# Scores of chunk 1 in the values' bank, experts chosen four pieces later, their exponential and the counts at later places

## The chip, the cores and the metric

The kernel runs on one core of a Trainium2 chip. Its time is the device time of one execution in microseconds (us); several executions are timed, and the median is given. One more execution is recorded by the hardware profiler, and all rows below come from that one.

## The reference

The input is 32 images of 3x224x224 and 32 texts of 77 tokens of 192 numbers.

1. Each image is cut into 16x16 patches, each patch becomes a row of 192 numbers (a product with a 768x192 matrix), and 256 rows are picked along a Hilbert curve. With the text rows this gives 333 tokens of 192 numbers per image, `h`.
2. `h += attention(layernorm(h))`. The attention has no softmax over tokens: a depthwise convolution of width 9 and a 16x16 product per head give a key, key times query gives `ca`, a small product of `ca` per head gives 9 scores per token and head (12 heads, 108 scores), and a softmax over the 9 scores weights a window of 9 neighbouring value rows.
3. `h += experts(layernorm(h))`. Each token goes to the 2 best of 8 experts, by logits `layernorm(h) @ Wg`. An expert takes a limited number of tokens, in the order of the tokens, so a running count per expert decides on each token's slot. An expert is `(x W1a * silu(x W1b)) W2`, and its result is added to the token's row with a weight.

```
dw = conv(q, width 9);  pw = per-head 16x16 product of dw + bias;  ca = pw * q
w  = softmax over 9 of (ca @ ak + bias);   v = q @ pt + bias
out[l] = sum over k of w[l, k] * v[l + k - 4]
```

## The kernel before

There are two stages. The first one (steps 1 and 2, the choice of experts, and the writing of each token's row to the slots of its experts) takes up to some 735 us of the trace, the experts' stage the rest. The change touches the first stage alone.

The first stage has a loop of 8 iterations, `it`. An iteration handles two pairs of images, p = 2 it and p + 1, on TensorE (PE), ScalarE (ACT) and VectorE (DVE), and the order on each engine is written out by hand; semaphores alone tie the engines together.

- **PE** does for each pair three convolutions (`conv`, L1231, 27 matmuls each), each followed by the values of one chunk of tokens (`values`, L1244 and L1249; the three chunks have 128, 128 and 77 tokens), then the patch matrix of a later pair (`patch`, L1201), the transposes of the next pair (`transposes`, L1217) and the scores of the three chunks (`scores`, L1262 and L1264). `values` write into the PSUM bank `bankV`, `scores` into `bankN`. `bankN` also holds, in other columns, the router's logits (`logits` and `route`, L1280 to L1296, spread between the matmuls of the second pair) and the counts of `counts_before` (L1305, L1306).
- **ACT** copies the results out of PSUM: `scores_out` (L588, L590) copies each chunk of scores into the row buffer and signals `kern_evac`. It also does the sums of the layer norms (`moments`, `slice_moments`), the norms, and small exponentials, `gate_exponential` among them (L646).
- **DVE** does `attend` (L775: key times query, needed by `scores`), `patches_out` (L765: adds the patch bias, waits until the row buffer has been stored), `low_tiles` (L784), the softmax over 9 in two halves (`softmax_top`, from L803, and `softmax_end`), and the weighted sums over the window of a group of four images. These sums are cut into pieces, one instruction each (L821 a product, L839 an addition), and `part(n)` does the next n of them. `top_two` (L872 to L901) picks the experts of a group; L872 reads the logits, L895 writes the difference that `gate_exponential` takes, L900 the counts that `counts_before` takes. `offsets` (L907) and `places` (from L916) turn counts into slots in the next iteration.
- **SP** issues transfers in one queue: `store` of a pair's rows to HBM (L319, L321) behind the last `kern_evac` of the pair, `load_txt` (L310) behind that store's landing, `load_window` (L333 to L348), which brings the rows of a group back in another layout behind the same landing, and images (L304). `softmax_top` of iteration it + 1 waits for `load_window(it, 1)`.
- Three pairs of transfers (`fill`, issued by ACT in iterations 1 and 2) write empty rows into the experts' slots, 3.4 MB per transfer.

In an iteration with a router (it > 1) three edges matter here. `scores(p + 1, 0)` waits for `lg_read`, the signal that this iteration's L872 has read the logits out of `bankN`. ACT runs `gate_exponential` just before `scores_out(p + 1)`, so that copy starts behind `top_two`. And each chunk's scores wait for the copy of the chunk before, as they share one bank:

```python
pe.wait_ge(ca_done, 3 * p + 3)
wait(pe, kern_evac, 3 * p + c)
if c == 0 and p > 3:
    if p % 2:
        pe.wait_ge(lg_read, p // 2 - 1)
```

Of the kernel before, what the change touches and what calls it, by code (L numbers as in the profile page):

```python
# [9 lines left out]
TI, TT, D = CURVE * CURVE, 77, 192  # L10
L = TI + TT
KC = CIN * PATCH * PATCH // 128
H, IPG, K = 12, 16, 9
# [48 lines left out]
def build(nc, x, txt, wpatch, tokb, dw, pw, pwb, akA, akB, ptA, ptB, ptb, wg, wgpair, W1, W2,  # L62
# [19 lines left out]
    with top:  # L82
# [63 lines left out]
        with st:  # L146
# [80 lines left out]
            bankV = pb("bankV")  # L227
            bankN = pb("bankN")
            LG, CN = 256, 448

# [263 lines left out]
            def _(act):  # L494
# [86 lines left out]
                def scores_out(p):  # L581
                    u = p % 2
                    for c in range(3):
                        act.wait_ge(kern_ready, 3 * p + c + 1)
                        if c == 0:
                            wait(act, row_stored[u], 64 * (p // 2))
                        T = CT[c]
                        nc.scalar.mul(rowb[u][0:T, c, :, 2 * D:2 * D + HA * K],  # L588
                                      bankN[0:T, 0:2 * HA * K].rearrange("p (m k) -> p m k", m=2), 1 / CSCALE)
                        nc.scalar.mul(rowb[u][0:T, c, :, 2 * D + HA * K:ROW],  # L590
                                      bankN[0:T, 2 * HA * K:2 * H * K].rearrange("p (m k) -> p m k", m=2), 1 / CSCALE)\
                          .then_inc(kern_evac, 1)
# [58 lines left out]
                for it in range(NG):  # L651
# [57 lines left out]
                    if not last(p + 1):  # L709
                        tiles_out(p + 2)  # L710
                    if it > 1:
                        gate_exponential(it - 2)
                    scores_out(p + 1)
                    if it > 1:
                        high_parts(it - 2, 1)
                slice_moments(NG - 2, 0)
                normalise_slice(NG - 2, 0)
# [30 lines left out]
            def _(dve):  # L748
# [362 lines left out]
                for it in range(NG):  # L1111
# [33 lines left out]
                    part(8)  # L1145
                    attend(p + 1, 2)
                    if it > 1:
                        top_two(h)
                    part(6 if it > 1 else 10)
                    if not last(p + 1):  # L1150
# [40 lines left out]
            def _(pe):  # L1191
# [47 lines left out]
                def values(p, c):  # L1239
                    u = p % 2  # L1240
                    pe.wait_ge(qT_done, 3 * p + 3)
                    wait(pe, v_evac, 3 * p + c)
                    T, lo = CT[c], PAD + 128 * c
                    T_.matmul(bankV[0:T, 0:2 * D], pick[:, 0:T], bias16[:, 0:2 * D], start=True, stop=False)  # L1244
# [8 lines left out]
                def scores(p, c):  # L1253
                    u = p % 2
                    pe.wait_ge(ca_done, 3 * p + 3)
                    wait(pe, kern_evac, 3 * p + c)
                    if c == 0 and p > 3:
                        if p % 2:
                            pe.wait_ge(lg_read, p // 2 - 1)
                        wait(pe, pre_read, p // 2 - 2)  # L1260
                    T, n = CT[c], HA * K
                    T_.matmul(bankN[0:T, 0:2 * H * K], pick[:, 0:T], bias16[:, 2 * D:NBIAS], start=True, stop=False)  # L1262
                    for t in range(3):
                        mm = T_.matmul(bankN[0:T, t * n:(t + 1) * n], ca[u][:, t, 128 * c:128 * c + T],  # L1264
                                       (akB_sb if t == 2 else akA_sb)[:, :], start=False, stop=(t == 2))
                    mm.then_inc(kern_ready, 1)
# [50 lines left out]
                for it in range(NG):  # L1317
                    p, h = 2 * it, it - 2
                    router = logits(h, p + 1) if it > 1 else None
                    for t in range(3):  # L1320
                        conv(p, t)
                        values(p, t)
                    if p + 2 < NPAIR:
                        patch(p + 2)
# [13 lines left out]
                    for c in range(3):  # L1338
                        scores(p + 1, c)
                    if it > 1:  # L1340
                        counts_before(h)
# [357 lines left out]
```

## Time and profile before

| what | value |
| --- | --- |
| median of 3 executions | 1358.54 us |
| lowest and highest | 1356.96 and 1359.58 us |
| profiled execution | 1353.73 us |
| its span, first to last instruction | 1351.9 us |
| granted TensorE clock over the span | 0.901 |
| busy share of the span | PE 84%, DVE 71%, ACT 47%, POOL 47% |

The page cuts the span into 40 slices of 33.8 us and shows the busy share of each in tenths (9 is 90% or more):

```profile
PE   5899778889899898753650399999999999999995
DVE  5115935999999999989777186666666666666663
PEclk9899888899988998765865699999999999999998
```

A wait is idle time of an engine, put down to what ended it ("<-"). SPq and ACTq are queues' instructions that issue a transfer, and a transfer's landing is the time until its last byte has arrived.

### The profile page before, as it was taken

How to read it: one execution, taken by the hardware profiler on the slowest of the kernel's cores; microseconds unless marked ns; L12 is line 12 of the kernel's file. 1: busy time of each engine (PE TensorE's matmuls, PEld its weight loads, DVE VectorE, ACT ScalarE, POOL GpSimd, SP SyncE). 2: the span in 40 equal slices, each digit the busy share in tenths (PEclk: the TensorE clock that was granted, in tenths of full speed). 3: DMA queues.
4: the chain of work that ended last, by engine and by line, in shares of the span. 5: the costliest groups of instructions: out<-in, count | busy, mean ns of one | idle time of the engine just before them, and what ended most of it. 6: DMA issues, size and time to landing. Idle time of an engine off the chain costs nothing. (4 is left out here: it accounts for less than half of the span.)

```text
span 1351.9 us, 30872 instructions
## 1 busy us (share of the span) xinstructions
PE 1134.1 (84%) x9328; PEld 967.1 (72%) x9328; DVE 954.0 (71%) x2069; ACT 631.6 (47%) x1993; POOL 634.6 (47%) x509
## 2 busy tenths in 40 slices
PE   5899778889899898753650399999999999999995
PEld 5677566677777677542340289999999999999995
DVE  5115935999999999989777186666666666666663
ACT  2444455666666666633231254444444444444442
POOL 1000112265655656455776355555545555555544
PEclk9899888899988998765865699999999999999998
DMA  9069999565757564639321544454445464544442
GB/s 323 10 170 307 296 300 293 144 191 147 224 145 222 140 192 128 151 114 283 107 59 54 132 70 65 60 69 60 65 61 70 56 67 64 63 60 66 66 62 31
DMA packets 210855, 175.37 MB, mean 130 GB/s; under 512 B 118088, under 2 KB 194166, under 8 KB 210704
## 3 DMA queue, kind: packets, MB, share of 16 engines
q1 hardware_dynamic: 166592, 114.66, 35.2%
q0 software_dynamic: 34000, 33.80, 15.4%
q10 hardware_dynamic: 10112, 24.94, 5.0%
q8 instruction: 89, 1.46, 0.4%
q14 instruction: 62, 0.51, 0.1%
HBM read 69.44 MB, written 87.89 MB: 116 GB/s over the span
## 5 line engine op out<-in xcount | busy, mean ns | idle before, releaser
L1467 POOL DMA_INDIRECT out<-yb,meta x175 | 284.9, 1628 | 286.3 <-DMA out<-yb,meta 195.0
L1494 ACT ACTIVATE silu<-bankG 128x256 f32<-128x256 f32 (+1 forms) x368 | 136.6, 372 | 278.6 <-PE bankG L1576 278.1
L139 POOL DMA_INDIRECT expert_inputs<-slot_rows,slots x176 | 219.6, 1247 | 67.3 <-issue 60.0
L1536 DVE TENSOR_TENSOR hidden<-silu,bankU 128x256 f32<-128x256 f32 (+1 forms) x368 | 149.7, 407 | 121.0 <-PE bankU L1576 61.8
L1231 PE MATMUL bankK<-normedT,conv_w 128*128 128x333 f16 x1296 | 224.6, 334 | 9.6 <-DVE conv_attn L775 5.1
L1231 PEld LDWEIGHTS bankK<-normedT,conv_w 128*128 128x128 f16 x1296 | 137.7, 108 | 81.4 <-DVE normedT L784 5.6
L1589 PE MATMUL bankY<-expert_weights,hidden_high 128*128 x700 | 172.3, 246 | 0.5 <-DVE hidden_low L1530 0.5
L1590 PE MATMUL bankY<-expert_weights,hidden_high 128*128 x700 | 172.4, 246 | 0.0
L821 DVE TENSOR_TENSOR prod<-window_values,kb 128x960 f32<-128x960 f32 (+1 forms) x135 | 169.3, 1260 | 4.3
L1591 PE MATMUL bankY<-expert_weights,hidden_low 128*128 x700 | 172.2, 246 | 0.0
L839 DVE TENSOR_TENSOR hidden_group<-hidden_group,prod 128x960 f32<-128x960 f32 (+1 forms) x135 | 168.5, 1248 | 0.5
L1490 ACT CAST hidden_high<-hidden 128x256 f16<-128x256 f32 (+1 forms) x368 | 143.0, 389 | 50.9 <-DVE hidden L1536 49.9
L1530 DVE TENSOR_TENSOR hidden_low<-hidden,hidden_high 128x256 f16<-128x256 f32 (+1 forms) x368 | 150.0, 408 | 14.0 <-ACT hidden_high L1490 1.5
L1201 PE MATMUL bankH<-wp_sb,patches 128*128 128x192 f32 x768 | 138.1, 338 | 10.2 <-DMA tokb_sb<-in_tokb 10.2
L1572 PE MATMUL bankG<-xeT,expert_weights 128*128 128x256 f16 (+1 forms) x368 | 98.9, 269 | 52.1 <-DMA xeT<-expert_inputs 50.1
L1201 PEld LDWEIGHTS bankH<-wp_sb,patches 128*128 128x128 f32 x768 | 130.2, 197 | 10.2 <-DMA tokb_sb<-in_tokb 10.2
L1511 DVE TENSOR_SCALAR yb<-bankY,slot_weight 128x192 f32<-128x192 f32 x175 | 65.4, 412 | 60.0 <-PE bankY L1591 60.0
L1576 PE MATMUL bankG<-xeT,expert_weights 128*128 128x256 f16 (+1 forms) x368 | 98.8, 269 | 0.1
L1575 PE MATMUL bankU<-xeT,expert_weights 128*128 128x256 f16 (+1 forms) x368 | 98.8, 269 | 0.0
L1576 PE MATMUL bankU<-xeT,expert_weights 128*128 128x256 f16 (+1 forms) x368 | 98.8, 269 | 0.0
L1572 PE MATMUL bankU<-xeT,expert_weights 128*128 128x256 f16 (+1 forms) x368 | 98.8, 269 | 0.0
L1574 PE MATMUL bankU<-xeT,expert_weights 128*128 128x256 f16 (+1 forms) x368 | 98.8, 268 | 0.0
(207 smaller groups left out, 2385.7 us busy)
## 6 DMA issues: line engine op xcount, KB each, us to landing
patches<-in_x SPq DMA_DIRECT2D x16, 1536.0 KB, 8.8
expert_inputs<-slot_rows ACTq DMA_DIRECT2D x6, 3430.0 KB, 20.9
token_rows<-rowbuf SPq DMA_DIRECT2D x32, 492.0 KB
window_values<-token_rows SPq DMA_DIRECT2D x32, 264.0 KB, 5.7
hidden_group<-token_rows SPq DMA_DIRECT2D x32, 264.0 KB, 6.8
window_values<-token_rows SPq DMA_DIRECT2D x32, 192.0 KB, 6.1
kb<-token_rows SPq DMA_DIRECT2D x32, 148.5 KB, 5.1
token_rows<-rowbuf SPq DMA_DIRECT2D x32, 148.0 KB
```

What stands on the lines that cost most here:

```text
L139: nc.gpsimd.indirect_dma_start(out=xslots[:, :], out_offset=bass.IndirectOffsetOnAxis(ap=idx[g % 2][:, k, r:r + 1], axis=0), in_=xrow[g % ...
L821: return V.tensor_tensor(to[:, 0:(hi - lo) * D].rearrange("p (a d) -> p a d", d=IPG), vx[g % 2][:, (lo + k) * D:(hi + k) * D].rearrange("p ...
L839: added[k] = done(V.tensor_tensor(acc, acc, prod[k % 2][:, 0:(hi - lo) * D], ALU.add))
L1201: mm = T_.matmul(bankH[c][:, m * D:(m + 1) * D], xb[u][:, m, kc * TI + c * 128:kc * TI + c * 128 + 128], wp_sb[:, kc, :], start=(kc == 0), ...
L1231: mm = T_.matmul(bankK[(u + t) % 2][:, 0:L], conv_w[:, t // 2, part_, k, :], qT[u][:, half, t, k:k + L], start=(n == 0), stop=(n == 3 * K ...
L1467: nc.gpsimd.indirect_dma_start(out=out[:, :], out_offset=bass.IndirectOffsetOnAxis(ap=to, axis=0), in_=yb[v][:, c, :] if real else yb[v][0 ...
L1530: V.tensor_tensor(hl[v][:, j, 0:s], hf[j % 2][:, 0:s], hh[v][:, j, 0:s], ALU.subtract)\
L1572: T_.matmul(o, w(0, lo), high, start=True, stop=False)
L1576: T_.matmul(o, w(1, F1 + lo), both, start=False, stop=True).then_inc(ready, 1)
L1589: T_.matmul(o, hh[v][:, j, cs], w(0, j), start=(j == 0), stop=False)
L1590: T_.matmul(o, hh[v][:, j, cs], w(1, j), start=False, stop=False)
L1591: mm = T_.matmul(o, hl[v][:, j, cs], w(0, j), start=False, stop=(j == NJ - 1))
```

## The change

- `bankS = [bankN, bankV, bankN]`: the scores of chunk 1 go to `bankV`. The scores of chunk 1 no longer wait for the copy of chunk 0, but for the copy of the pair's last values (done earlier). Those of chunk 2 wait for the copy of chunk 0 only. The next pair's first `values` wait for the copy of chunk 1's scores.
- In the iteration's last stretch on DVE, `top_two` stands behind four more pieces of the window sums; the number of pieces is the same in all.
- ACT runs `gate_exponential` behind `scores_out(p + 1)` and behind the copy of `high_parts`.
- PE runs `counts_before` of a group not at the end of the iteration but in the next one, behind the first `conv` and `values`. In the last iteration it also stands at the end.
- The wait on `lg_read` is left as it is.

```diff
+            bankS = [bankN, bankV, bankN]
...
-                                      bankN[0:T, 0:2 * HA * K].rearrange("p (m k) -> p m k", m=2), 1 / CSCALE)
+                                      bankS[c][0:T, 0:2 * HA * K].rearrange("p (m k) -> p m k", m=2), 1 / CSCALE)
...
-                    if it > 1:
-                        gate_exponential(it - 2)
                     scores_out(p + 1)
                     if it > 1:
                         high_parts(it - 2, 1)
+                        gate_exponential(it - 2)
...
                     attend(p + 1, 2)
+                    part(4)
                     if it > 1:
                         top_two(h)
-                    part(6 if it > 1 else 10)
+                    part(2 if it > 1 else 6)
...
                     wait(pe, v_evac, 3 * p + c)
+                    if c == 0:
+                        wait(pe, kern_evac, 3 * p - 1)
...
-                    wait(pe, kern_evac, 3 * p + c)
+                    wait(pe, kern_evac, 3 * p + (1 if c == 2 else 0))
+                    if c == 1:
+                        pe.wait_ge(v_evac, 3 * p + 3)
...
                         values(p, t)
+                        if t == 0 and it > 2:
+                            counts_before(h - 1)
...
-                    if it > 1:
+                    if last(p + 1):
                         counts_before(h)
```

## Rows read from the trace of the kernel before

**Rows 1.** Busy time by stretch: one iteration each, then the experts' stage.

```profile
core 0: us, PE busy (x) PEld busy (x) DVE busy (x) ACT busy (x) POOL busy (x), PEclk, DMA share, GB/s
315.50:384.75 69.25, 62.16 (x436) 51.03 (x435) 67.26 (x96) 45.48 (x161) 42.77 (x38) 0.95 0.68 184
735.00:1352.00 617.00, 569.88 (x5780) 520.27 (x5780) 376.37 (x1195) 260.27 (x740) 313.08 (x202) 0.96 0.48 66
```

**Rows 2.** Waits of PE from 30 to 720 us: total, times, longest.

```profile
PE bankK L1356 <- DVE expert_weights L821: 28.8, 4, 18.0
PE bankN L1262 <- ACT rowbuf L590: 22.3, 32, 3.0
```

**Rows 3.** Timeline of PE, pair 9's scores: start, duration (us), what.

```profile
382.78 0.26 PE L1262 MATMUL bankN<-bias_parts,bias_rows 96*128 96x216 f16 x1
...
384.75 0.25 PE L1262 MATMUL bankN<-bias_parts,bias_rows 96*128 96x216 f16 x1 [1.07 <-ACT rowbuf L590]
...
386.24 0.26 PE L1262 MATMUL bankN<-bias_parts,bias_rows 96*77 96x216 f16 x1 [0.59 <-ACT rowbuf L590]
...
388.33 6.62 PE L1231 MATMUL bankK<-normedT,conv_w 128*128 128x333 f16 x27
```

**Rows 4.** Timeline of PE, pair 3's scores, at the lower clock.

```profile
161.59 0.34 PE L1262 MATMUL bankN<-bias_parts,bias_rows 96*128 96x216 f16 x1 [0.59 <-ACT rowbuf L590]
...
163.75 0.37 PE L1262 MATMUL bankN<-bias_parts,bias_rows 96*77 96x216 f16 x1 [0.59 <-ACT rowbuf L590]
...
164.68 0.76 PE L1231 MATMUL bankK<-normedT,conv_w 128*128 128x333 f16 x2
```

**Rows 5.** Timeline of DVE, from the last attend of iteration 3.

```profile
310.34 0.56 DVE L775 SCALAR_TENSOR_TENSOR conv_attn<-bankK,pwb_sb,conv_attn 128x333 f32<-128x333 f32 x1
310.81 0.24 DVE L872 COPY lg<-bankN 128x88 f32<-128x88 f32 x1
...
315.59 1.33 DVE L839 TENSOR_TENSOR hidden_group<-hidden_group,prod 128x1152 f32<-128x1152 f32 x1
...
318.24 2.74 DVE L839 TENSOR_TENSOR hidden_group<-hidden_group,prod 128x1152 f32<-128x1152 f32 x2
...
328.04 0.16 DVE L907 TENSOR_TENSOR off<-bankN,base 128x16 f32<-128x16 f32 x1
...
336.30 1.39 DVE L803 TENSOR_REDUCE kmax<-kb 128x132 f32<-128x1188 f32 x1
```

**Rows 6.** SP's first store and last window load of that turn; the load's landing.

```profile
317.88 0.38 SPq L319 DMA_DIRECT2D token_rows<-rowbuf  x1
...
329.75 0.61 SPq L338 DMA_DIRECT2D window_values<-token_rows  x1
...
DMA to landing us min/median/max: 6.5/6.5/6.5
```

**Rows 7.** Timeline of DVE: the waits for the logits.

```profile
451.24 0.25 DVE L872 COPY lg<-bankN 128x88 f32<-128x88 f32 x1 [1.48 <-PE bankN L1296]
...
591.70 0.25 DVE L872 COPY lg<-bankN 128x88 f32<-128x88 f32 x1 [0.53 <-PE bankN L1296]
```

**Rows 8.** Timeline of DVE: its waits for transfers before it is full.

```profile
113.68 1.39 DVE L803 TENSOR_REDUCE kmax<-kb 128x132 f32<-128x1188 f32 x1 [5.48 <-DMA window_values<-token_rows]
...
180.76 1.02 DVE L765 TENSOR_TENSOR rowbuf<-bankH,tokb_sb 128x384 f32<-128x384 f32 x2 [5.08 <-DMA token_rows<-rowbuf]
...
219.80 1.02 DVE L765 TENSOR_TENSOR rowbuf<-bankH,tokb_sb 128x384 f32<-128x384 f32 x2 [10.92 <-DMA token_rows<-rowbuf]
```

**Rows 9.** DMA queues from 190 to 222 us: ACT's (q10) and SP's (q1).

```profile
q10 hardware_dynamic: 1824, 7.02, 56.1%
q1 hardware_dynamic: 2019, 4.50, 41.2%
```

**Rows 10.** Busy time by stretch: behind a wait of 4.7 us, behind one of 2.95 us.

```profile
225.00:229.00 4.00, 3.96 (x16) 3.49 (x16) 3.96 (x5) 4.00 (x16) 1.31 (x2) 0.50 1.10 226
245.80:249.90 4.10, 2.86 (x18) 2.60 (x19) 4.07 (x5) 1.70 (x5) 0.00 (x0) 0.64 0.00 0
```

More of the change, by code:

```diff
@@ L588, in scores_out @@
                         nc.scalar.mul(rowb[u][0:T, c, :, 2 * D:2 * D + HA * K],
-                                      bankN[0:T, 0:2 * HA * K].rearrange("p (m k) -> p m k", m=2), 1 / CSCALE)
+                                      bankS[c][0:T, 0:2 * HA * K].rearrange("p (m k) -> p m k", m=2), 1 / CSCALE)
                         nc.scalar.mul(rowb[u][0:T, c, :, 2 * D + HA * K:ROW],
-                                      bankN[0:T, 2 * HA * K:2 * H * K].rearrange("p (m k) -> p m k", m=2), 1 / CSCALE)\
+                                      bankS[c][0:T, 2 * HA * K:2 * H * K].rearrange("p (m k) -> p m k", m=2), 1 / CSCALE)\
                           .then_inc(kern_evac, 1)
@@ L1261, in scores @@
                     T, n = CT[c], HA * K
-                    T_.matmul(bankN[0:T, 0:2 * H * K], pick[:, 0:T], bias16[:, 2 * D:NBIAS], start=True, stop=False)
+                    bank = bankS[c]
+                    T_.matmul(bank[0:T, 0:2 * H * K], pick[:, 0:T], bias16[:, 2 * D:NBIAS], start=True, stop=False)
                     for t in range(3):
-                        mm = T_.matmul(bankN[0:T, t * n:(t + 1) * n], ca[u][:, t, 128 * c:128 * c + T],
+                        mm = T_.matmul(bank[0:T, t * n:(t + 1) * n], ca[u][:, t, 128 * c:128 * c + T],
                                        (akB_sb if t == 2 else akA_sb)[:, :], start=False, stop=(t == 2))
```

## The prediction

> **What bounds the kernel now.** I read the busy time by stretch first. In an iteration of 69.25 us DVE is busy for 67.26 us and PE for 62.16 us [rows 1]; DVE has no idle of over 0.3 us between 220.7 us and 590 us but the one in front of L872 at 451 us. The missing 2 us are some 0.03 us between instructions that depend on each other. The waits come next: PE stands still 32 times for the copy of a chunk of scores, 22.3 us in all, but at the end of the stage it waits for DVE for 28.8 us in four waits [rows 2]. So from 220 us on DVE's queue of work sets the end of the first stage, and PE's own idle costs nothing as long as DVE isn't made to wait for it. The experts' stage (617 us, [rows 1]) begins when that queue is done. Before 220 us it is different: DVE waits for transfers, the last time for 10.92 us until 219.80 us [rows 8], and those transfers hang on PE's scores. So the change can gain before 220 us, and behind it only what it takes from DVE's idle or adds to it.
>
> **1. The banks, before 220 us.** Two waits of 0.59 us each fall away per pair (pair 9 in [rows 3] has 0.59 and, with the exponential, 1.07): chunk 1 follows chunk 0 at once, and when chunk 1 is through (0.95 us) the copy of chunk 0 is done. That is 1.2 us per pair, and at the lower clock up to 0.6 us more, since an interrupted chunk there lasts 1.6 us instead of 0.9 [rows 4]. The store of the pair leaves earlier by that much.
> Pairs 0 and 1 pass it on whole: pair 1's store and loads end in the wait at 113.68 us [rows 8]; 2.4 us. Pair 2's store lands in a filled DMA just ahead of DVE's use of it; half of the 1.2 us and a little of the clock, 0.7 us. Pair 3's store ends the wait at 180.76 us, pair 4's the one at 219.80 us [rows 8], each up to 1.85 us earlier. They run beside the fills: from 190 to 222 us the two queues together take 97% of the DMA engines, 7.02 MB for the fill and 4.50 MB for SP [rows 9]. I take half, 0.9 us each. Sum: 2.4 + 0.7 + 0.9 + 0.9 = 4.9 us gained. Bounds: 2.4 us (the filled DMA ends at its own time) and 2.4 + 1.2 + 1.85 + 1.85 = 7.3 us.
> SP's queue got 41.2% beside the fill's 56.1% [rows 9], so a store doesn't stand behind the fill. The Trainium skill (DMA: Bandwidth & Descriptors, Queues, rings and completion order) has each DMA engine take turns between its queues by packets; by that rule an earlier store lands earlier by the whole, and the term would be 7.3 us.
>
> **2. Experts chosen behind four more pieces.** Let t be the start of L872 as it is now (310.81 us in iteration 3), which is also where the added pieces start. They are an addition, a product and two additions: 315.59 to 320.98 us, 5.4 us [rows 5]. DVE's work stays the same, only its order changes.
> *Gain:* DVE's waits for the logits, 1.48 and 0.53 us [rows 7], are covered by the pieces. 2.0 us gained (bounds: 0, if other waits take their place; 4.1, if the 2.1 us for a late convolution just ahead of the second one also go).
> *Cost:* `scores(p + 1, 0)` still wait for `lg_read`. PE is ready at t + 2.4 us (382.78 in [rows 3]; t there is 380.36) and now has to wait until t + 5.4 + 0.4 = t + 5.85 us. So a wait for DVE takes the place of the waits for ACT. Behind it the three chunks last 2.5 us at full clock (0.95 + 0.95 + 0.65) or 4.3 us at the lower one (1.56 + 1.56 + 1.15, [rows 4]), and the last copy ends 0.45 us later. Which clock? Behind PE's wait of 4.7 us the granted clock was 0.50 for the next 4 us, behind one of 2.95 us it was 0.64 over some 4 us [rows 10]; the level is 1.2 instead of 2.4 GHz. The new waits are 3 to 5 us long, so I take 3.75 us for the scores: copy done at t + 10.05 us, where it is now done at t + 7.0 us.
> What is queued behind: SP stores the pair only then, and DVE's `softmax_top` needs the landed loads of it. In iteration 3 the first store goes out at 317.88 us (copy done at 317.80 us), the last load at 329.75 us, and it lands 6.5 us later at 336.3 us, when DVE has just come to L803 (336.30 us, t + 25.5 us) [rows 5, 6]. There is no slack at all in that turn. There are five such turns (iterations 2 to 6); from the copy to the landing they take 16.4, 18.5, 17.0, 16.1 and 16.5 us, and DVE comes to L803 at t + 25.2 us in the others. With the copy at t + 10.05 us DVE stands still for 1.3, 3.0, 1.8, 0.9 and 1.3 us: 8.4 us. With the full clock (copy at t + 8.8 us) 0.0, 1.8, 0.6, 0 and 0.1 us: 2.5 us. With all three chunks at the lower clock (t + 10.6 us) 11.0 us. I take four parts of the 8.4 to one of the 2.5, 7.2 us lost; bounds 2.5 and 11.0 us.
>
> The Trainium skill (TensorE: Matmul & The Clock Gate, What's actually happening) calls the half rate the default that activity lifts. By that rule all five turns begin at 1.2 GHz and this term is 8.4 us or more.
>
> **3. The exponential later.** ACT no longer holds the copy of chunk 0 for `top_two`; the waits for it (1.07 us in [rows 3], 2.95 us once) are already counted as PE's idle and gain nothing on DVE. At its new place it starts at about t + 11 us and is 0.2 us long; `places` takes it behind L907 at t + 17.2 us [rows 5]. ACT was idle there. Nothing; if ACT is late, up to 0.7 us a turn on its own next sums, which have some us of room.
>
> **4. The counts later.** L907 reads them at t + 17.2 us (328.04, [rows 5]). PE now starts the next convolution at t + 9.6 to 10.1 us; it takes 4.0 us at full clock and 6.62 us at the lower [rows 3], the values 1.3 us, the counts 0.8 us: t + 16.5 to 17.8 us. Nothing on most turns, at most 0.6 us, and DVE would lose it again from the wait at L803 a few us later. So 0, bounds 0 and 3 us over five turns.
>
> **Sum.** -4.9 - 2.0 + 7.2 + 0 = +0.3 us on the profiled execution of 1353.73 us. The median of the timed runs is 4.8 us above that; with the same difference 1358.54 + 0.3 = 1358.8 us.
>
> **The rivals.**
> *A, the early gain wins (faster).* The DMA passes the earlier stores on nearly whole (6.5 us), and PE comes back from its wait at full clock or the loads land sooner (3.5 us lost): -6.5 - 2.0 + 3.5 = -5.0, 1353.5 us. For it: the two queues share [rows 9]. Against it: the clock behind waits [rows 10].
> *B, the wait on `lg_read` wins (slower).* One mechanism: PE held back by the later L872, and through the store and the load DVE at L803. It decides when the lost time is over some 8 us, that is when the three chunks last over 3.8 us. With 4.3 us and the early gain at its lower bound: -2.4 - 2.0 + 11.0 = +6.6, 1365.1 us. For it: the turn with no slack and the clock; against it: four turns have 1 to 2 us of slack.
> *C, PE bounds.* Then the 22.3 us of waits [rows 2] go and the time falls to 1336 us. For it: PE's 62.16 of 69.25 us. Against it: DVE's 67.26 us, and PE's 28.8 us of waiting for DVE at the end.
>
> **Chances.** Forecast (the terms cancel to within 2.7 us) 0.40; A 0.26, C 0.03, B 0.31. A difference of 0.2% is 2.7 us, about what can be told from no change here. Faster 0.29, same 0.40, slower 0.31. The likeliest case alone gives 1356 to 1361 us; for 8 in 10 the range takes in A and most of B: 1352.5 to 1365.5 us.
>
> **What would show it.** In the profile after: PE's waits for L590 in front of L1262 down from 32 to few; in their place about six waits of 3 to 5 us at every second L1262, ended by DVE at L872. The granted clock in the few us behind them. DVE's waits at L803 in iterations 3 to 7 (0.9 to 3 us each), ended by the window loads. The end of DVE's wait at 219.80 us some 5 us earlier, no wait in front of L872. The prediction is wrong in its step 2 if L803 finds its data ready, in its step 1 if the wait at 219.80 us ends less than 2.4 us earlier, and in its base if the period of an iteration falls below DVE's 67 us of work plus its gaps.

## The result, and the profile after

| | changed kernel | kernel before, same chip |
|---|---|---|
| median of 6 runs | 1346.87 us (1343.15 to 1351.98) | 1358.4 us (1354.11 to 1360.16) |
| profiled execution, its span | 1345.54 us, 1343.7 us | 1353.73 us, 1351.9 us |
| mean granted clock of it | 0.903 | 0.901 |

The ratio is 0.9928, 95% interval 0.9906 to 0.9949: 0.7% faster. The forecast was 1358.8 us, no change, with a range of 1352.5 to 1365.5 us; the time lies 5.6 us below that range. In the first pair of profiles two things were wrong in size: the early gain was 7.6 us and not 4.9 us, and the loop lost nothing on balance where I had it lose 5.2 us. The rest lies between one profiled execution and the median of the runs, and the experiments below show a part that I had put at nothing: two banks gain in the pairs behind 220 us too.

The page of the changed kernel, busy time:

```profile
PE 1119.6 (83%) x9328; PEld 964.9 (72%) x9328; DVE 954.6 (71%) x2069; ACT 630.5 (47%) x1993; POOL 641.6 (48%) x509
```

Every engine named here runs as many instructions as before (PE 9328, DVE 2069, ACT 1993, POOL 509), and DVE's busy time is the same within 0.6 us. PE's busy time fell from 1134.1 to 1119.6 us, which I didn't take apart. For DVE, what moved is idle time. First the end of DVE's waits before it is full (timeline of DVE, the changed kernel: start, duration, what, and in brackets how long it had stood idle and for whom):

```profile
109.50 1.39 DVE L803 TENSOR_REDUCE kmax<-kb 128x132 f32<-128x1188 f32 x1 [6.57 <-DMA window_values<-token_rows]
...
211.59 1.02 DVE L765 TENSOR_TENSOR rowbuf<-bankH,tokb_sb 128x384 f32<-128x384 f32 x2 [12.30 <-DMA token_rows<-rowbuf]
...
330.49 1.39 DVE L803 TENSOR_REDUCE kmax<-kb 128x132 f32<-128x1188 f32 x1 [1.13 <-DMA window_values<-token_rows]
...
380.00 0.25 DVE L872 COPY lg<-bankN 128x88 f32<-128x88 f32 x1
```

The first two answer to [rows 8]: 113.68 us has become 109.50 us, and 219.80 us has become 211.59 us. That is 8.2 us, all of the difference in span (1351.9 to 1343.7 us). 0.6 us of it comes from the first loads: DVE's first L765 starts at 16.09 us instead of 16.72 us, which the change doesn't touch. The rest, 7.6 us, is the gain before DVE is full. The last two lines answer to [rows 5] and [rows 7]: a small wait for the window load at L803, and, before 600 us, no wait in front of L872 any more.

DVE's waits from 225 to 600 us (what waited, for what, total us, times, longest), the changed kernel:

```profile
DVE kmax L803 <- DMA window_values<-token_rows: 3.0, 4, 1.1
DVE rowbuf L765 <- DMA token_rows<-rowbuf: 1.4, 3, 0.7
```

and the kernel before, first profiled execution:

```profile
DVE conv_attn L775 <- PE bankK L1231: 2.1, 1, 2.1
DVE lg L872 <- PE bankN L1296: 2.0, 2, 1.5
```

Old waits of 4.1 us went, new ones of 4.4 us came. In this pair of profiles the loop gave and took nothing: -8.2 (early) - 4.1 + 4.4 = -7.9 us, against -8.2 us of span.

PE's waits from 30 to 720 us, the changed kernel:

```profile
PE bankK L1364 <- DVE expert_weights L821: 25.7, 4, 15.4
PE bankN L1268 <- DVEq L874: 23.9, 6, 5.6
```

The 32 waits for the copies of scores in [rows 2] are gone, and six waits of up to 5.6 us for L872 stand in their place (`lg_read` is signalled behind it, L874). PE's wait at the end of the stage is 25.7 us where it was 28.8 us: DVE's queue still sets the end. Pair 9's scores, timeline of PE, the changed kernel:

```profile
380.57 0.34 PE L1268 MATMUL bankN<-bias_parts,bias_rows 96*128 96x216 f16 x1 [5.60 <-DVEq L874]
...
381.92 0.39 PE L1268 MATMUL bankV<-bias_parts,bias_rows 96*128 96x216 f16 x1
...
383.32 0.39 PE L1268 MATMUL bankN<-bias_parts,bias_rows 96*77 96x216 f16 x1
...
384.27 4.59 PE L1232 MATMUL bankK<-normedT,conv_w 128*128 128x333 f16 x27
```

Against [rows 3] the three chunks now stand together (1.35 and 1.40 us apart, at the lower clock) but begin only when DVE lets them. The convolution behind them takes 4.59 us, not 6.62 us.

### The profile page after: what moved, and what is told of

Read it like the earlier page. It is cut to its first block and busy times, and to the rows that moved or that the text cites. A ratio compares the mean times of both kernels' runs of the same rounds, so it can differ in the third digit from the quotient of the medians.

```text
span 1343.7 us, 30878 instructions
## 1 busy us (share of the span) xinstructions
PE 1119.6 (83%) x9328; PEld 964.9 (72%) x9328; DVE 954.6 (71%) x2069; ACT 630.5 (47%) x1993; POOL 641.6 (48%) x509
## 3 DMA queue, kind: packets, MB, share of 16 engines
q0 software_dynamic: 34000, 33.80, 15.9%
## 5 line engine op out<-in xcount | busy, mean ns | idle before, releaser
L139 POOL DMA_INDIRECT expert_inputs<-slot_rows,slots x176 | 227.7, 1294 | 69.2 <-issue 61.4
L1232 PE MATMUL bankK<-normedT,conv_w 128*128 128x333 f16 x1296 | 209.3, 318 | 18.3 <-DVE normedT L784 11.5
L1232 PEld LDWEIGHTS bankK<-normedT,conv_w 128*128 128x128 f16 x1296 | 130.7, 103 | 81.1 <-DVE normedT L784 14.1
L424 POOL TENSOR_TENSOR tmp<-variance,pool_constants 128x6 f32<-128x6 f32 x16 | 11.5, 722 | 184.7 <-ACT normed L535 184.7
L1584 PE MATMUL bankU<-xeT,expert_weights 128*128 128x256 f16 (+1 forms) x368 | 98.8, 269 | 0.1
L1580 PE MATMUL bankU<-xeT,expert_weights 128*128 128x256 f16 (+1 forms) x368 | 98.8, 269 | 0.0
L1582 PE MATMUL bankU<-xeT,expert_weights 128*128 128x256 f16 (+1 forms) x368 | 98.8, 269 | 0.0
```

What stands on the lines that cost most here:

```text
L139: nc.gpsimd.indirect_dma_start(out=xslots[:, :], out_offset=bass.IndirectOffsetOnAxis(ap=idx[g % 2][:, k, r:r + 1], axis=0), in_=xrow[g % ...
L1232: mm = T_.matmul(bankK[(u + t) % 2][:, 0:L], conv_w[:, t // 2, part_, k, :], qT[u][:, half, t, k:k + L], start=(n == 0), stop=(n == 3 * K ...
L1580: T_.matmul(o, w(0, lo), high, start=True, stop=False)
L1582: T_.matmul(o, w(1, lo), high, start=False, stop=False)
L1584: T_.matmul(o, w(1, F1 + lo), both, start=False, stop=True).then_inc(ready, 1)
```

## The experiments

Two theories stood against each other. *Theory 1:* the banks bring the whole gain, most of it before DVE is full, and the later choice of the experts costs little beside them. *Theory 2:* the later choice gains too, since it covers DVE's waits for logits. Each kernel below is given with its median and its ratio to the kernel before, run beside it on the same chip.

### The two halves alone

`banks_only` is the kernel before with `bankS` and its waits:

```diff
+            bankS = [bankN, bankV, bankN]
...
+                    if c == 0:
+                        wait(pe, kern_evac, 3 * p - 1)
...
-                    wait(pe, kern_evac, 3 * p + c)
+                    wait(pe, kern_evac, 3 * p + (1 if c == 2 else 0))
+                    if c == 1:
+                        pe.wait_ge(v_evac, 3 * p + 3)
```

> Theory (two parts: VectorE is full from 220 us on and the banks only bring that point forward; the order on VectorE covers waits for logits at the price of waits for window loads): the end of the wait at 219.8 us comes 8 us earlier, as in the changed kernel, the waits for the logits (1.48, 0.53 us and the 2.1 us just ahead) stay, no waits at L803 of over 0.3 us behind 220 us; time 7 to 9 us below before. Rival 1 (earlier stores land by half): 5 us below. Rival 2 (TensorE bounds the loop): 20 us below, as all 32 waits for the copies go.

1344.21 us, ratio 0.9917 (0.9888 to 0.9945), span 1341.3 us: 13.6 us below the kernel before, where 7 to 9 us were expected. DVE's wait does end at 211.61 us, as expected; the gain behind it was not.

`order_only` is the kernel before with everything else of the change:

```diff
...
+                    part(4)
                     if it > 1:
                         top_two(h)
-                    part(6 if it > 1 else 10)
+                    part(2 if it > 1 else 6)
...
+                        if t == 0 and it > 2:
+                            counts_before(h - 1)
...
```

> The kernel before with the four pieces ahead of the choice of experts, the later exponential and the later counts, scores in one bank. Theory: nothing gained before 220 us; TensorE waits 3 to 6 us for lg_read and then twice 0.6 us for the copies, the last copy ends at t + 11.4 us (t: start of L872 in the kernel before), so VectorE waits at L803 for 0.5 to 2.5 us in each of five iterations (8 us in all), less 3.6 us for the logits: 4 to 6 us above before. Rival (the order is what gains): 3 to 6 us below before.

1370.03 us, ratio 1.0087 (1.0059 to 1.0115), span 1369.2 us. The banks alone give all that the change gives. The order alone is slower, and by more than expected. Its scores, timeline of PE of `order_only`:

```profile
251.56 0.34 PE L1262 MATMUL bankN<-bias_parts,bias_rows 96*128 96x216 f16 x1 [3.58 <-DVEq L873]
...
253.72 0.34 PE L1262 MATMUL bankN<-bias_parts,bias_rows 96*128 96x216 f16 x1 [0.59 <-ACT rowbuf L590]
```

With one bank the waits for the copies still stand behind the new one, so chunks follow each other by 2.15 us at the lower clock instead of 1.4 us, and the last copy ends at t + 10.6 to t + 11.9 us. DVE pays for it, `order_only`, 225 to 600 us:

```profile
DVE kmax L802 <- DMA window_values<-token_rows: 3.8, 5, 0.9
DVE conv_attn L774 <- PE bankK L1231: 3.1, 4, 1.0
DVE rowbuf L764 <- DMA token_rows<-rowbuf: 3.1, 5, 1.3
```

That is 10.0 us where the kernel before has 4.1 us, 5.9 us more. Two other parts make up its span. DVE's last early wait ends at 223.94 us (219.80 before), 4.1 us later, of which 2.2 us are there from the start (its first L764 is at 18.87 us, before at 16.72 us). And between 600 and 735 us DVE waits for 22.6 us instead of 15.9 us, 6.7 us more, 4.0 us of them at L820 for the token sums. Together that is 16.7 of 17.3 us. Only for the first part do I have a reason; the others I didn't take apart. The early 4.1 us can't be laid to the order: the work of those engines is in the same order there, and the kernel before itself was full at 222.54 us in another execution (below). The medians differ by 12.3 us.

### The order undone or halved, with two banks

`after_old_place` is the changed kernel with the four pieces back behind the choice; exponential and counts stay late:

```diff
-                    part(4)
                     if it > 1:
                         top_two(h)
-                    part(2 if it > 1 else 6)
+                    part(6 if it > 1 else 10)
```

> The changed kernel with the choice of experts at its old place ahead of the four pieces. Theory: the early 8 us stay, the waits at L803 and L765 behind 220 us (4.4 us in sum) go, the waits for the logits and the late convolution (3.6 us) come back: within 1.5 us of the changed kernel. Rival 1 (four pieces gain): 4 us above the changed kernel. Rival 2 (the wait on lg_read costs what was forecast, 7 us): 5 us below it.

1347.69 us, ratio 0.9934 (0.9911 to 0.9958), span 1345.8 us.

`after_two_pieces` puts two pieces ahead and four behind:

```diff
-                    part(4)
+                    part(2)
...
-                    part(2 if it > 1 else 6)
+                    part(4 if it > 1 else 8)
```

> The changed kernel with two pieces ahead of the choice of experts instead of four. Theory: L872 at t + 2.7 us still covers the waits for the logits (1.5 us at most), TensorE waits 0.7 to 2 us instead of 3.4 to 5.6, the last copy ends at t + 6 to 7.5 us, the window loads land before L803: 3 to 4.5 us below the changed kernel, 12 us below before. Rival (landing of the loads doesn't follow the copies): as the changed kernel.

1347.10 us, ratio 0.9929 (0.9907 to 0.9951), span 1345.1 us. From the first nothing was expected (within 1.5 us of the changed kernel), and nothing came; from the second 3 to 4.5 us were expected, and nothing came either. In both the waits at L803 and L765 did vanish; others took their place. DVE, 225 to 600 us, `after_two_pieces`:

```profile
DVE conv_attn L775 <- PE bankK L1232: 1.8, 1, 1.8
DVE off L907 <- PE bankN L1312: 1.7, 2, 1.0
```

and `after_old_place`:

```profile
DVE off L907 <- PE bankN L1311: 2.5, 5, 1.0
...
DVE lg L872 <- PE bankN L1301: 0.9, 2, 0.5
```

L907 reads the counts of the chosen experts, and the counts are now behind a convolution and the values. When the choice comes earlier, L907 does too, and the counts do not. So here the four pieces and the later counts belong together: with fewer pieces ahead, one wait of DVE is traded for another.

### Pairs 0 to 4, and the pairs behind them

Three kernels from the kernel before, with two banks for some of the pairs only. `banks_early` has this, `banks_3_4` has `p in (3, 4)` and `banks_late` has `p >= 5`:

```diff
+            def two_banks(p):
+                return p <= 4
...
+                        bank = bankV if c == 1 and two_banks(p) else bankN
...
-                    wait(pe, kern_evac, 3 * p + c)
+                    wait(pe, kern_evac, 3 * p + ((1 if c == 2 else 0) if two_banks(p) else c))
+                    if c == 1 and two_banks(p):
+                        pe.wait_ge(v_evac, 3 * p + 3)
```

> The kernel before with the second bank for the scores of pairs 0 to 4 alone. Theory (the whole gain of the banks comes before VectorE is full, and VectorE bounds what follows): VectorE's wait for the rows of pair 4 ends at 211.6 us, 8 us earlier, and everything behind keeps that distance: time as with the banks for all pairs, 8 to 11 us below before. Rival (part of the gain comes from TensorE's shorter waits behind 220 us): half of it, 4 to 6 us below before.

1348.88 us, ratio 0.9932 (0.9909 to 0.9955), span 1351.5 us.

> The same for pairs 3 and 4 alone, whose stores share the DMA with the fills. Theory (queues share, an earlier store lands earlier by the whole): each pair's store goes out 1.2 us earlier plus 0.6 us for the clock, the wait now ended at 219.8 us ends 3 to 4 us earlier, time 3 to 4 us below before. Rival (the filled DMA ends at its own time, as forecast): 1.8 us earlier at most, under 2 us in time.

1353.65 us, ratio 0.9975 (0.9955 to 0.9994), span 1351.6 us.

> The kernel before with the second bank for pairs 5 to 15 alone. Theory: nothing before 220 us; behind it TensorE's waits for the copies go, but VectorE was not waiting for them; only its waits for the logits may shrink (up to 2 us): time 0 to 2 us below before. Rival: TensorE bounds the loop, 22 waits of 0.6 to 3 us go, 14 us below before.

1351.14 us, ratio 0.9952 (0.9933 to 0.9970), span 1350.1 us.

The kernel before stood at 1357.61 us beside them: -8.7, -4.0 and -6.5 us. Early and late together make -15.2 us, close to the -13.6 us of `banks_only`. The late pairs were a miss: 0 to 2 us were expected. For pairs 3 and 4 the median agrees with what was expected (3 to 4 us), but the wait in the profile doesn't (1.7 us earlier, below, where 3 to 4 us were expected); what makes up the rest of the 4.0 us isn't shown.

`banks_3_4` and `banks_late` differ before 220 us only in pairs 3 and 4. Issues of SP, `banks_3_4`:

```profile
165.47 0.38 SPq L322 DMA_DIRECT2D token_rows<-rowbuf  x1
...
166.82 1.57 SPq L324 DMA_DIRECT2D token_rows<-rowbuf  x1
...
181.80 0.32 SPq L313 DMA_DIRECT2D rowbuf<-in_txt  x1
...
201.72 0.39 SPq L322 DMA_DIRECT2D token_rows<-rowbuf  x1
```

and `banks_late`, whose pairs 3 and 4 are as before:

```profile
166.97 0.38 SPq L322 DMA_DIRECT2D token_rows<-rowbuf  x1
...
168.31 0.45 SPq L324 DMA_DIRECT2D token_rows<-rowbuf  x1
...
181.76 0.32 SPq L313 DMA_DIRECT2D rowbuf<-in_txt  x1
...
203.58 0.39 SPq L322 DMA_DIRECT2D token_rows<-rowbuf  x1
```

L313 waits for the store to land. A store is four transfers. Pair 3's began to go out 1.50 us earlier, but the issue of its fourth (L324) took 1.57 us instead of 0.45 us, so that it was wholly out at 168.39 us instead of 168.76 us, only 0.37 us earlier; it landed at the same time, 181.8 us. Pair 4's went out 1.86 us earlier, with no such delay, and ends DVE's wait at 218.14 us instead of 219.86 us, 1.7 us earlier. One passes nothing on, the other nearly all; half for each was right in the sum (1.7 against 1.8 us) and right for neither. What held the fourth issue isn't shown.

The profiled execution of `banks_early` took 4.4 us more than its median, and DVE waits for 11.6 us in it between 225 and 600 us. Half of that is the clock in one place. Windows behind the point where DVE is full (211.69 us), in the columns of [rows 1], `banks_early`:

```profile
224.00:230.00 6.00, 5.62 (x22) 5.37 (x22) 5.93 (x5) 2.60 (x7) 3.62 (x3) 0.50 0.77 148
230.00:236.00 6.00, 6.00 (x25) 5.91 (x24) 3.48 (x4) 1.64 (x4) 0.00 (x0) 0.51 0.00 1
```

and `banks_only`, which runs the same program up to pair 5 and has DVE full at 211.61 us:

```profile
224.00:230.00 6.00, 5.62 (x38) 5.41 (x38) 5.93 (x5) 3.65 (x10) 3.53 (x3) 0.88 0.72 143
230.00:236.00 6.00, 6.00 (x45) 5.96 (x44) 4.81 (x10) 2.16 (x7) 0.00 (x0) 1.00 0.02 5
```

PE is busy for 11.62 of 12 us in both, and gets 47 instructions done in the one and 83 in the other. What DVE then waits for, timeline of `banks_early`:

```profile
239.39 0.25 DVE L876 COPY lg<-bankN 128x88 f32<-128x88 f32 x1 [5.88 <-PE bankN L1305]
```

So at full clock PE's room in front of the logits is enough, and at half clock it isn't: 5.88 us in one place, in one execution. That the timed runs had the full clock there isn't shown.

### Pairs 0 and 1 alone, and the kernel before again

`banks_0_1` is `banks_early` with `return p <= 1`.

> The kernel before with the second bank for the scores of pairs 0 and 1 alone. Theory (the term I sized at 2.4 us lacked the clock: with the waits closed no convolution of pairs 0 to 2 runs at the lower level, 1.5 us, and no scores, 0.6 us): pair 2's scores start 4 to 5 us earlier than before (at 118 to 118.5 us, counted with the same first instruction), VectorE's wait for the rows of pair 4 ends 4 us earlier or more, time 4 to 6 us below before. Rival (the waits alone, as forecast): 2.4 us earlier there and 2 to 3 us in time.

1351.26 us, ratio 0.9973 (0.9952 to 0.9993), span 1349.7 us: 4.25 us below the kernel before beside it (4 to 6 us expected). Timeline of PE, `banks_0_1`:

```profile
94.52 4.00 PE L1235 MATMUL bankK<-normedT,conv_w 128*128 128x333 f16 x27
...
118.94 0.26 PE L1271 MATMUL bankN<-bias_parts,bias_rows 96*128 96x216 f16 x1
```

the kernel before, from pair 1's second chunk:

```profile
94.95 0.25 PE L1262 MATMUL bankN<-bias_parts,bias_rows 96*128 96x216 f16 x1 [0.59 <-ACT rowbuf L590]
...
96.44 0.26 PE L1262 MATMUL bankN<-bias_parts,bias_rows 96*77 96x216 f16 x1 [0.59 <-ACT rowbuf L590]
...
97.11 5.50 PE L1231 MATMUL bankK<-normedT,conv_w 128*128 128x333 f16 x27
...
123.03 0.26 PE L1262 MATMUL bankN<-bias_parts,bias_rows 96*128 96x216 f16 x1
```

The convolution took 5.50 us behind two stops of 0.59 us, and 4.00 us without them (4.00 us in the changed kernel too, 5.61 us in the second profile of the kernel before). The granted clock in its first 3 us, the kernel before and then the changed one:

```profile
97.00:100.00 3.00, 3.00 (x14) 1.72 (x13) 0.00 (x0) 0.40 (x2) 0.00 (x0) 0.50 0.46 165
```

```profile
94.00:97.00 3.00, 3.00 (x23) 2.05 (x22) 0.00 (x0) 0.00 (x0) 0.00 (x0) 1.00 0.67 236
```

One level, 1.2 GHz, against the other, 2.4 GHz. Which convolution it is differs. In the third profile of the kernel before it is the one behind pair 0's scores:

```profile
71.81 5.34 PE L1231 MATMUL bankK<-normedT,conv_w 128*128 128x333 f16 x27
...
101.04 4.00 PE L1231 MATMUL bankK<-normedT,conv_w 128*128 128x333 f16 x27
```

Of the six profiles with the stops in pairs 0 and 1 (the kernel before three times, `order_only`, `banks_3_4`, `banks_late`) each has one such convolution of 5.31 to 5.61 us, four times behind pair 0 and twice behind pair 1; of the eight profiles without these stops none has one. The start of pair 2's scores moves from 123.03 us to 118.94 us; `banks_0_1` began 0.55 us later (its first L765 is at 17.27 us), so the two pairs give 4.6 us. The changed kernel, from its own start, has the same 4.6 us. The rows account for it: a chunk's scores start 1.49 us behind those of the chunk before with a stop and 0.74 us without, so that each of the four stops costs 0.75 us and not its 0.59 us (3.0 us); the convolution adds 1.50 us and the last chunk 0.17 us. DVE is full at 217.11 us, 3.2 us earlier by the same count, where 4 us or more were expected: a near miss. 0.9 us of what is lost on the way is the convolution behind pair 2's stops, 4.89 us here and 4.00 us in the kernel before. The pieces don't add up to the changed kernel's 7.6 us: 3.2 us (pairs 0 and 1) and 1.7 us (3 and 4) leave 2.7 us for pair 2 and for what they do together, which wasn't tried by itself.

The unchanged kernel was profiled twice more.

> The kernel before, unchanged, for one more profile: its first profiled execution was 4 to 5 us shorter than the median of its timed ones. Theory (TensorE in the kernel before is often held at the lower clock and its lateness reaches VectorE as waits for convolutions and logits): a profiled execution of 1356 to 1361 us has 3 to 7 us more of such waits of VectorE between 225 and 600 us than the first one's 4.1 us, or reaches 220 us later. Rival: the difference lies in the experts' stage.

1357.25 us, span 1355.5 us, clock 0.896. DVE's waits from 225 to 600 us:

```profile
DVE lg L872 <- PE bankN L1296: 5.7, 4, 2.5
DVE conv_attn L775 <- PE bankK L1231: 1.8, 1, 1.8
```

> The same once more, as one execution may be an uncommon one. Theory and rival as for the second look at the kernel before.

1359.19 us, span 1357.4 us, clock 0.897:

```profile
DVE lg L872 <- PE bankN L1296: 3.1, 3, 1.6
DVE conv_attn L775 <- PE bankK L1231: 1.8, 1, 1.8
DVE kmax L803 <- DMA window_values<-token_rows: 0.3, 1, 0.3
```

Here DVE is full only at 222.54 us. So the waits for logits that I read as 2.0 us are 2.0, 5.7 and 3.1 us in three executions of one kernel, and the spans 1351.9, 1355.5 and 1357.4 us. Over 24 runs of it the mean granted clock lies between 0.892 and 0.905, and the time goes with it (correlation -0.84).

The waits are not all of the difference. The table cuts each profile at two points: the end of DVE's last early wait, counted from its first L765 (lines as in the kernel before), and DVE's last instruction of the first stage (L1053, at 729.67 us in the first profile of the kernel before).

| kernel | until DVE is full, us | from there to the end of the first stage, us | experts' stage, us |
|---|---|---|---|
| before, three profiles | 203.1, 202.1, 204.9 | 509.9, 512.0, 512.0 | 622.2, 624.2, 622.8 |
| `order_only` | 205.1 | 522.6 | 622.7 |
| `banks_0_1` | 199.8 | 509.8 | 622.8 |
| `banks_3_4` | 202.0 | 511.2 | 622.3 |
| `banks_early` | 195.3 | 517.3 | 622.5 |
| `banks_late` | 203.7 | 506.5 | 623.7 |
| `banks_only` | 195.3 | 507.6 | 622.1 |
| changed | 195.5 | 509.6 | 622.5 |
| `after_old_place` | 194.8 | 511.2 | 622.7 |
| `after_two_pieces` | 195.1 | 510.6 | 622.9 |

Of the 3.6 us that the second profile of the kernel before is longer than the first, 1.9 us lie in the experts' stage, which I had named as the rival of the waits. Of the third's 5.5 us, 2.7 us are there when DVE is full. So 202 to 205 us with one bank in pairs 0 to 4 (five profiles, the same program up to there) stand against 194.8 to 195.5 us with two (five profiles): 8.6 us between the means, close to the 8.7 us of `banks_early` in medians. The 7.6 us of the first pair of profiles were on the low side, and with a spread of 3 us the 3.2 and 1.7 us for single pairs are rough. Behind that point `banks_only` and `banks_late` take 507.6 and 506.5 us, the profiles with one bank in the late pairs 509.8 us or more. That the late pairs gain is thus shown by two profiles as well as by the medians.

With two banks in the late pairs, `banks_late`, the same waits are:

```profile
DVE lg L876 <- PE bankN L1305: 1.8, 3, 0.7
DVE conv_attn L779 <- PE bankK L1235: 0.4, 1, 0.4
```

2.2 us against 4.1, 7.5 and 5.2 us. That is 1.9 us less than in the execution that I had read and 3.4 us less than the mean of the three, on the way to the 6.5 us between the medians. `banks_only` has 1.8 us of them, and the three other kernels with one bank in the late pairs 4.3, 6.4 and 11.6 us.

### Waits taken away for good

`own_banks` is the changed kernel with chunks 0 and 2 in `bankV` and chunk 1 in `bankK[u]`. The scores then share no bank with the logits and no longer wait for `lg_read`:

```diff
...
-                    if c == 1:
+                    if c == 0:
                         pe.wait_ge(v_evac, 3 * p + 3)
-                    if c == 0 and p > 3:
-                        if p % 2:
-                            pe.wait_ge(lg_read, p // 2 - 1)
-                        wait(pe, pre_read, p // 2 - 2)
                     T, n = CT[c], HA * K
-                    bank = bankS[c]
+                    bank = bankK[u] if c == 1 else bankV
...
```

Left out here are the copies, which read the same banks, a new wait of PE for the copies of the pair before at its second convolution, and a longer wait for copies at its first values.

> The changed kernel with no scores in bankN at all: chunks 0 and 2 in bankV, chunk 1 in the bank of convolutions that is free then, so the scores no longer wait for lg_read or pre_read; four pieces ahead of the choice of experts, exponential and counts as in the changed kernel. Theory: TensorE's waits of 3.4 to 5.6 us at lg_read go, the last copy ends at t + 5.5 us, VectorE's waits at L803 and L765 behind 220 us (4.4 us) go and the waits for the logits stay covered: 3 to 5 us below the changed kernel, 12 to 14 us below before. Rival (what is won there is lost at another wait of VectorE, as with two pieces ahead): within 1.5 us of the changed kernel.

1345.82 us, ratio 0.9918 (0.9892 to 0.9945), span 1343.9 us. The waits at L803 went, the time stayed, within about 1 us of the changed kernel, where 3 to 5 us less were expected: its rival came. With the 1.8 us at L775, 4.2 us of waits are left in the loop. In their place stand four waits of up to 1.0 us at L907, 2.4 us in all, the one of iteration 3 (0.95 us) at 323.18 us: the late counts again, this time with the four pieces ahead of the choice. `own_banks_counts` puts them ahead of the first values:

```diff
                         conv(p, t)
-                        values(p, t)
                         if t == 0 and it > 2:
                             counts_before(h - 1)
+                        values(p, t)
```

> The kernel with no scores in bankN and with the counts ahead of the first values instead of behind them. Theory: the two waits of 0.95 us in front of L907 go, since the counts are ready 1.3 us earlier: 1 to 3 us below that kernel, at 1343 to 1345 us. Rival: within 1 us of it.

1343.46 us, ratio 0.9913 (0.9889 to 0.9937), span 1341.0 us. With 1.8 us at L775 and 0.2 us at L784, 2.0 us of waits are left, 2.4 us fewer than in the changed kernel's loop, and the span is 2.7 us shorter. The median is in the expected 1343 to 1345 us, but on another chip, where the kernel before took 1355.51 us: it is 12.0 us below that one, and `own_banks` was 11.8 us below its own. So in the timed runs the rival came (within 1 us). The interval of its ratio overlaps that of the changed kernel (0.9906 to 0.9949), of `own_banks` and of `banks_only`, so it isn't shown to be faster than any of them.

## Why the prediction was wrong, by its own steps

**What bounds the kernel: right.** DVE's queue sets the end of the first stage before and after; the period of an iteration did not fall to PE's, and in the first pair of profiles DVE's waits explain the span within 0.3 us (in the other two of the kernel before the experts' stage has its part). Rival C didn't come.

**Step 1, the banks before 220 us: wrong in the term for pairs 0 and 1.** Forecast 4.9 us with bounds of 2.4 and 7.3 us; measured 7.6 us. I took 2.4 us for the four stops of pairs 0 and 1 and gave the clock a part only in the later pairs. Measured are 4.6 us at pair 2's scores. 1.5 of the missing 2.2 us is the convolution that ran in part at half rate behind the stops (5.50 to 4.00 us), 0.6 us is that a stop costs 0.75 us and not 0.59 us, and 0.17 us is the last chunk (0.47 to 0.30 us). The row for the convolution was there to be read at 97.11 us; I had looked at pair 3 [rows 4] and pair 9 [rows 3] alone. When DVE is full, 3.2 us of the 4.6 us are left if pair 2 keeps its stops. So the term for pair 2, 0.7 us, was too small as well: with what the pairs do together it is 2.7 us, and this part isn't taken apart. The half for pairs 3 and 4 was right in the sum, 1.7 us against 1.8 us.

**The banks behind 220 us: put at nothing, and wrong.** I counted the shorter stops of PE there as idle that costs nothing. `banks_late`, which has two banks in those pairs alone, is 6.5 us faster in medians. DVE's small waits for PE are fewer with them (1.8 and 2.2 us in two profiles, 4.1 to 11.6 us in six with one bank and the old order).

The Trainium skill (DMA: Bandwidth & Descriptors, Queues, rings and completion order) has each DMA engine take turns between its queues by packets. Pair 4 agrees with what I drew from that (1.86 us earlier out, 1.7 us earlier in). Pair 3 can't decide: its store was wholly out only 0.37 us earlier, and landed at the same time. The 7.3 us that this reading gave for the term stand nearest to the measured 7.6 us, but by luck: pairs 3 and 4 gave 1.7 us, not the 3.7 us that it counts for them, and the clock made up the difference.

**Step 2, the gain: 4.1 us instead of 2.0 us in the profiles.** The late convolution in front of L775 (2.1 us) went with the waits at L872. I had it as the upper bound. There can be more to gain, since the waits that go sum to 4.1, 7.5 and 5.2 us in the three profiles of the kernel before. Nor does it need the later choice: `banks_only` has 1.8 us of these waits left without any of it. I had booked a gain of the banks under the order.

**Step 2, the cost: 4.4 us instead of 7.2 us.** Its mechanism came as forecast. PE waits six times for L872, up to 5.6 us; in four of the five turns the scores run at half rate (in iteration 3 from the second chunk on) and the copy ends at t + 10.24, 10.08, 10.35 and 10.35 us (forecast t + 10.05 us); in turn 5, where the wait was 0.59 us, it ends at t + 8.59 us (forecast for full clock t + 8.8 us). The step that failed is the path from the copy to the landing: 16.4, 16.3, 15.6, 16.5 and 16.3 us, where I had kept the 18.5 and 17.0 us of the old turns 3 and 4. Why these two are shorter now isn't shown. Issues of SP in iteration 3, the changed kernel:

```profile
314.20 0.38 SPq L320 DMA_DIRECT2D token_rows<-rowbuf  x1
...
323.88 1.00 SPq L339 DMA_DIRECT2D window_values<-token_rows  x1
```

This last load takes 6.6 us to land, which gives the 330.49 us at which L803 starts. DVE's waits at L803 were 0.66, 1.13, 0.23, 0 and 0.99 us, 3.0 us where I had 8.4 us for these turns at half clock. A wait that I did not name came with them, at L765 for the store to have landed, 1.4 us; in three turns it brings DVE to L803 later and so shortens the wait there. The Trainium skill (TensorE: Matmul & The Clock Gate, What's actually happening) calls half rate the default that activity lifts. That all five turns begin at 1.2 GHz, as I had it by that rule, holds for three: behind waits of 3.41, 5.60 and 5.60 us the granted clock was 0.50 from the first chunk on. Behind 3.92 us the first matmul took 0.25 us, as at full clock, and the clock fell within the first chunk (0.65 over 310.05 to 311.13 us); the one behind 0.59 us ran at 1.00.

**Steps 3 and 4: nothing, as forecast, in the changed kernel.** No wait of DVE for the exponential, and none for the counts. In its three variants that keep the counts behind the first values, two with fewer pieces ahead and `own_banks` with four, the counts cost 1.7 to 2.5 us of waits. Neither edit was tried alone.

**The base: wrong.** I carried the sum from one profiled execution to the median as if both were made up alike; but the waits, the time until DVE is full and the experts' stage all differ between executions of one kernel, by 3.4, 2.8 and 2.0 us in the three profiles. The execution of the kernel before was 4.7 us below its median, that of the changed kernel 1.3 us. Of the 11.5 us between the medians the two first profiles show 8.2 us. In medians the banks give 8.7 us early (forecast 4.9) and 6.5 us late, and the changed kernel gains 2.0 us less than `banks_only`, each against the kernel before beside it, where the forecast for steps 2 to 4 was 5.2 us lost; the intervals of these two overlap, so that even these 2.0 us aren't shown by the timed runs. The profiles point the same way: behind the point where DVE is full, the changed kernel and its two variants in the order take 509.6 to 511.2 us, the two kernels with two banks there and the old order 506.5 and 507.6 us, and `own_banks` and `own_banks_counts`, which have no wait on `lg_read`, 507.5 and 506.3 us.

**The rivals.** A named the direction and the place (an early gain nearly whole, loads that land sooner) and was 6.6 us short, for the same missing clock and the gain behind 220 us. B's mechanism is real: in `order_only` DVE has 5.9 us more of waits between 225 and 600 us, though that leaves a good part of its 12.3 us without a reason. It didn't decide in the changed kernel, where the banks shorten the very path that it lengthens: the last copy ends at t + 10.1 to 10.4 us in the turns at half rate, and at t + 10.6 to 11.9 us in `order_only`.

## What to carry to other kernels

Price a stop of an engine with what runs behind it: two stops of 0.59 us cost 1.5 us by themselves and 1.5 us more in the next convolution. An engine that doesn't bound the kernel can still pass its stops on: here they came back as small waits of DVE, and the pairs where I had put the gain at nothing gave 6.5 us. When a forecast rests on small waits of the bounding engine, take several profiles of the same kernel, since these waits were 4.1, 7.5 and 5.2 us in three of them. And when one change holds an edit that lengthens a path and one that shortens it, price them along the same path and not one after the other.

## What the hardware showed that I had not expected

- Short stops can bring the lower clock: behind two waits of 0.59 us the granted clock was 0.50 (1.2 GHz) for the next 3 us, without them 1.00. In six of six profiles with such stops in two pairs, one of the two following convolutions took 5.31 to 5.61 us; in eight of eight without them both took 4.00 us. Not behind every stop does it come, and the level differs from run to run at one place, 0.50 in `banks_early` and 0.88 and 1.00 in `banks_only` from 224 to 236 us, where both had PE busy for the same 11.62 us of 12. What decided it between those two isn't settled.
- Beside a large transfer, an issue of a store can itself be held: 1.57 us for the fourth one of pair 3 in `banks_3_4`, 0.45 us in `banks_late`. That store, begun 1.50 us earlier but wholly out only 0.37 us earlier, landed at the same time; the next one, wholly out 1.87 us earlier, landed 1.7 us earlier.
